# Cross attentions in key-chunk units of all sixteen heads, with projections between maxima and the first context handled in the stage ahead

**Profile.** How to read it: one execution, slowest core, us unless ns; L and a number is a source line. 1 busy time by engine, 2 the same in 40 slices (tenths; PEclk the granted TensorE clock), 3 DMA queues, 4 the chain that set the end, 5 groups by cost and what they waited for, 6 DMA issues and landing times.

```text
span 1115.3 us, 20083 instructions
## 1 busy us (share of the span) xinstructions
PE 885.7 (79%) x8128; PEld 784.9 (70%) x8128; DVE 562.4 (50%) x1127; ACT 344.3 (31%) x605; POOL 382.1 (34%) x227
## 2 busy tenths in 40 slices
PE   1797648878787687999956989886688888869994
PEld 1686637767666686999944877766467677658994
DVE  2467224444441153578668776532244554317886
ACT  1333312334332361532420211221234353313331
POOL 2112533445342331334024686964101020023340
PEclk9788765889865686999978999985658897558998
DMA  5000153344420211121000000010513341001110
GB/s 193 23 1 1 42 149 89 111 105 111 125 64 21 90 38 38 38 76 39 1 19 1 1 1 0 1 53 15 138 44 84 76 112 49 2 29 44 56 42 29
DMA packets 34870, 59.91 MB, mean 54 GB/s; under 512 B 5360, under 2 KB 27792, under 8 KB 33668
## 3 DMA queue, kind: packets, MB, share of 16 engines
q1 hardware_dynamic: 34250, 56.12, 17.7%
q10 hardware_dynamic: 542, 2.68, 0.7%
HBM read 35.16 MB, written 0.82 MB: 32 GB/s over the span
## 4 chain that ended last, share of the span: by engine, by line
PE 58%; DVE 14%; issue 9%; POOL 7%; DMA 5%; ACT 4%; SPq 2%; DVEq 0%; POOLq 0%; ACTq 0%
PE PB L1382 34%; PE PB L1585 5%; PE PB L1532 4%; PE PB L1804 4%; PE PB L1570 3%; PE PB L1785 2%; DMA mrows<-mask_dram 2%; PE PB L1564 2%; POOL vp L546 1%; POOL pens L463 1%; DVE xmx L1101 1%; SPq L273 1%; DVE kg L1266 1%; DMA wraw<-wx_dram 1%; DVE masked L1098 1%
## 5 line engine op out<-in xcount | busy, mean ns | idle before, releaser
L1532 PE MATMUL PB<-k,q 32*100 32x362 f32 x256 | 109.2, 467 | 29.9 <-DVE xmx L1098 20.7
L734 ACT ACTIVATE xp<-PB 128x800 f32<-128x800 f32 (+1 forms) x96 | 80.4, 838 | 161.6 <-PE PB L1570 161.4
L1098 DVE CUSTOM_DVE_ANT_0 masked<-PB,pen 100x361 f32<-100x361 f32 x128 | 65.6, 532 | 85.6 <-PE PB L1532 84.6
L1101 DVE TENSOR_REDUCE xmx<-PB 100x1 fp32r<-100x361 f32 x128 | 64.2, 529 | 74.7 <-PE PB L1532 73.2
L1532 PEld LDWEIGHTS PB<-k,q 32*100 32x100 f32 x256 | 48.5, 193 | 59.1 <-DVE xmx L1098 27.8
L1570 PE MATMUL PB<-q,k 32*128 32x100 f32 (+1 forms) x1536 | 86.1, 301 | 2.8 <-ACT xp L734 2.0
L1570 PEld LDWEIGHTS PB<-q,k 32*128 32x128 f32 (+1 forms) x1536 | 78.5, 225 | 6.0 <-ACT xp L734 2.4
L1198 DVE TENSOR_TENSOR hL<-h,hH 128x400 fp32r<-128x400 f32 x64 | 63.3, 1003 | 23.4 <-ACT hH L817 23.4
L1804 PE MATMUL PB<-a1pT,vp 100*128 100x100 f32 x512 | 65.6, 294 | 5.1 <-ACT a1pT L855 5.1
L546 POOL TENSOR_TENSOR vp<-a1v,rows 100x4096 f32<-100x4096 f32 x8 | 68.5, 8566 | 2.1 <-ACT a1v L846 2.1
L1804 PEld LDWEIGHTS PB<-a1pT,vp 100*128 100x128 f32 x512 | 64.3, 209 | 6.8 <-issue 3.6
(11 more groups left out here) (284 smaller groups left out, 2468.0 us busy)
## 6 DMA issues: line engine op xcount, KB each, us to landing
k<-ksH SPq DMA_DIRECT2D x64, 181.0 KB, 3.1
f0raw<-we_dram SPq DMA_DIRECT2D x8, 1024.0 KB, 5.0
craw<-ctxT_dram SPq DMA_DIRECT2D x16, 384.0 KB, 3.6
k<-ksL SPq DMA_DIRECT2D x32, 181.0 KB, 3.2
f1raw<-wf_dram SPq DMA_DIRECT2D x12, 384.0 KB, 3.2
mrows<-mask_dram SPq DMA_DIRECT2D x32, 142.2 KB
q<-qstH SPq DMA_DIRECT2D x32, 100.0 KB, 2.4
wraw<-wx_dram SPq DMA_DIRECT2D x5, 512.0 KB, 3.6
```

Source lines behind the costliest of these rows:

```text
L734: nc.scalar.activation(xa["p"][0:CHUNK[c], c, gp].rearrange("p j g q -> p j (g q)"), PB[0:CHUNK[c], 2:6, 0:200], ACT.Exp).then_inc(sem("x_ ...
L1098: ins = nc.vector.tensor_tensor_reduce(xa["masked"][:, h % 2], sc, xa["pen"][:, s % 3, 0:S2], 1.0, -3e38, ALU.add, ALU.max, at)
L1101: ins = nc.vector.tensor_reduce(at, sc, AX.X, ALU.max)
L1532: nc.tensor.matmul(PB[0:S, h % 2, 0:NK], xa["q1"][s // 2 % 2][rr, h // 4, s % 2], xa["k2"][s % 3][rr, h // 4], start=True, stop=True).then ...
```

**Timings so far.**

| what | value |
|---|---|
| median of three runs | 1122.75 us (1120.65 to 1128.53) |
| the profiled execution, its own time | 1117.07 us |
| its span | 1115.3 us |
| mean granted TensorE clock | 0.817 |
| busy: PE / weight load / VectorE / ScalarE / GpSimd | 79% / 70% / 50% / 31% / 34% |
| chain that ended last, share by engine | PE 58%, DVE 14%, issue 9%, POOL 7%, DMA 5% |

**Reference program.**

```python
def _L0_xattn_ref(query, key, value, mask, Wq, bq, Wk, bk, Wv, bv):
    ...
    q = _split_heads(query @ Wq.T + bq, B)
    k = _split_heads(key @ Wk.T + bk, B)
    v = _split_heads(value @ Wv.T + bv, B)
    scores = jnp.einsum('bhqd,bhkd->bhqk', q, k) / math.sqrt(HEAD_DIM)
    scores = jnp.where(mask[:, None, :, :] == 0, NEG_INF, scores)
    attn = jax.nn.softmax(scores, axis=-1)
    out = jnp.einsum('bhqk,bhkd->bhqd', attn, v)
    ...
x = _layernorm(x + _L0_attn_ref(x, ...), axis=-1)
x = _layernorm(x + _L0_xattn_ref(x, ctx_1024, ctx_1024, mask_BxSxS2_if1, ...), axis=-1)
...
x = _layernorm(x + _L1_attn_ref(x, ...), axis=-1)
x = _layernorm(x + _L1_xattn_ref(x, ctx_1024, ctx_1024, ...), axis=-1)
```

**Change tried.**

- The transposed scores run in three units (a key chunk, all 16 heads, 400 columns in each of four banks) instead of six of 200 columns. One exponential covers 1600 columns a partition instead of 800. `attend` is called once for each chunk.
- All sixteen maxima of a context are transposed and stored at once, by one DMA instead of two.
- In the prologue, only the second context's projections and the queries come first; the values of the third lie between the maxima of the first. In the loop, single projections stand between maxima.
- Keys and values of the first context, their splits, the fills of `k3`, `mrows` and `xv`, the turn tile and the first masks are issued in the last or first step of a0 (for x1: at the end of a1). The fills of `q1` are gone, those of `q2` go from GpSimd to VectorE, and buffers are placed so that nothing of them overlaps what a0 and a1 still use.
- Order on SyncE: mask rows of the next context come ahead of the wait for the maxima, and keys behind the maxima.

```diff
...
@@ -244,20 +247,19 @@
...
-                    def max_rows(s, gp):
-                        sp.wait_ge(sem("x_mr"), 2 * s + gp + 1)
-                        sp.dma_start(xa["q2"][s // 2 % 2][1::32, 2 * gp:2 * gp + 2, s % 2].bitcast(F32), xa["mr"][:, gp].bitcast(F32)).then_inc(sem(f"x_m{gp}"), 16)
+                    def max_rows(s):
+                        sp.wait_ge(sem("x_mr"), s + 1)
+                        sp.dma_start(xa["q2"][s // 2 % 2][1::32, :, s % 2].bitcast(F32), xa["mr"][:].bitcast(F32)).then_inc(sem("x_m"), 16)
 
                     contexts(s0)
-                sp.wait_ge(sem("x"), through(prev[l]))
-                if l in ("x0", "x1"):
-                    if l == "x0":
-                        masks(s0)
-                    contexts(s0 + 1)
-                    sp.wait_ge(sem("x_set"), SET[l])
-                    keys(s0)
-                    queries(0)
-                    if l == "x0":
+                    if l == "a1":
+                        load_weights("x1")
+                    if x == "x0":
+                        for s in range(3):
+                            masks(s)
                         sp.wait_ge(sem("x_mzero"), 1)
                         for j in range(4):
                             sp.dma_start(xa["mrows"][32 * j:32 * j + TURN, :, 0:S].bitcast(F32),
                                          cols_in[0:S, COLS["ident"]:COLS["ident"] + S].rearrange("(t i) q -> i t q", t=4)).then_inc(sem("x_traw"), 16)
+                        contexts(s0 + 1)
+                        mask_rows(0)
+                        keys(s0)
+                        mask_rows(1)
+                    else:
+                        contexts(s0 + 1)
+                if l in ("x0", "x1"):
+                    if l == "x1":
+                        keys(s0)
+                    queries(0)
                     contexts(s0 + 2)
-                    if l == "x0":
-                        masks(s0 + 1)
-                        mask_rows(0)
                     keys(s0 + 1)
                     queries(1)
-                    max_rows(s0, 0)
-                    if l == "x0":
-                        masks(s0 + 2)
-                        if LAYERS > 3:
-                            load_weights("a1", [0])
+                    max_rows(s0)
+                    if l == "x0" and LAYERS > 3:
+                        load_weights("a1", [0])
                     for s in range(s0, s0 + B):
                         t = s - s0
-                        max_rows(s, 1)
-                        if l == "x0" and t + 1 < B:
+                        if l == "x0" and 1 < t + 1 < B:
                             mask_rows(s + 1)
                         if t + 3 < B:
                             contexts(s + 3)
                         if t in (2, 4):
                             queries(t // 2 + 1)
+                        if l == "x0" and t + 3 < B:
+                            masks(s + 3)
+                        if t + 1 < B:
+                            max_rows(s + 1)
                         if t + 2 < B:
                             keys(s + 2)
-                        if t + 1 < B:
-                            max_rows(s + 1, 0)
-                        if l == "x0" and t + 3 < B:
-                            masks(s + 3)
                         if l == "x0" and LAYERS > 3 and t == 4:
                             load_weights("a1", [1])
                     if l == "x0" and LAYERS > 2:
...
@@ -438,6 +456,15 @@
                                 a0["rs"][:, b].unsqueeze(2).broadcast_to([S, A0_H, S]), ALU.mult).then_inc(sem("a_p"), 1)
                         if before is not None:
                             place(l, before)
+                        elif LAYERS > 1:
+                            for n in range(3):
+                                nc.gpsimd.memset(xa["k3"][n][:].bitcast(F32), 1.0).then_inc(sem("x_k3set"), 1)
+                            nc.gpsimd.memset(xa["mrows"][:], 0).then_inc(sem("x_mzero"), 1)
+                            nc.gpsimd.memset(xa["v"][:], 1.0).then_inc(sem("x_vset"), 1)
+                            split_context(0)
+                        if after is None and LAYERS > 1:
+                            split_context(1)
+                            penalty_rows(0)
 
                     pipeline(g, body)
                     norm(l, PAIRS - 1)
...
+                            nc.gpsimd.tensor_tensor(xa["xb"][:], xtok[:, 2 * n:2 * n + 2], xa["bo"][:].unsqueeze(1).broadcast_to([S, 2, D]), ALU.add).then_inc(sem("x_xb"), 1)
+
                     lower_queries(0)
...
-                        late = (t - 2) // 2 if l == "x0" and t >= 2 and t % 2 == 0 else (t - 3) // 2 if l == "x1" and t >= 3 and t % 2 else None
+                        even = (t - 2) // 2 if t >= 2 and t % 2 == 0 else None
                         if l == "x0":
-                            bias(s)
-                        if t + 2 < B:
-                            penalty(s + 2)
-                        if t + 1 < B:
-                            penalty_rows(s + 1)
-                        if late is not None:
-                            deviation(l, late)
-                            place(l, late)
-                        if l == "x1":
-                            bias(s)
+                            bias(t)
+                            if t + 1 < B:
+                                penalty_rows(s + 1)
+                            if 2 < t + 2 < B:
+                                penalty(s + 2)
+                            if even is not None:
+                                norm(l, even)
+                        else:
+                            if even is not None:
+                                bias(even)
+                            if even is not None and even:
+                                place(l, even - 1)
                         if t in (1, 3):
                             lower_queries((t + 3) // 2)
                         if t + 3 < B:
                             split_context(s + 3)
                         if l == "x0" and LAYERS > 3 and t in (3, 6):
                             split_weights("a1", [t // 4])
+                        if l == "x1" and t >= 3 and t % 2:
+                            deviation(l, (t - 3) // 2)
+                    if l == "x1":
+                        bias(PAIRS - 1)
+                        place(l, PAIRS - 2)
                     norm(l, PAIRS - 1)
                 if l == "f0":
...
+                    def exponentials(s, c):
+                        act.wait_ge(sem("x_sp"), 3 * s + c + 1)
                         if s > s0:
...
-                    def exponentials(s, n):
-                        gp, c = n // 3, n % 3
-                        act.wait_ge(sem("x_sp"), 6 * s + n + 1)
-                        if s > s0 and n == 0:
-                            act.wait_ge(sem("x_pv"), s)
-                        nc.scalar.activation(xa["p"][0:CHUNK[c], c, gp].rearrange("p j g q -> p j (g q)"), PB[0:CHUNK[c], 2:6, 0:200],
+                            act.wait_ge(sem("x_pv"), 3 * s - 2 + c)
...
@@ -1458,6 +1515,14 @@
                             pe.wait_ge(sem("a_v"), i + 1)
                             queries(after)
                             keys(after)
+                        elif LAYERS > 1:
+                            pe.wait_ge(sem("a_v"), i + 1)
+                            pe.wait_ge(sem("w_split"), pieces("x0"))
+                            for m in range(KH):
+                                context_keys(0, m, 4 + m)
+                            pe.wait_ge(sem("a0_res"), 2 * i)
+                            for c in range(3):
+                                context_values(0, c, 6 + c // 2)
                         for b in range(2):
                             pe.wait_ge(sem("a_p"), 2 * i + b + 1)
...
-                        for g in range(2):
-                            h = 8 * gp + 4 * g
-                            ins = nc.tensor.matmul(PB[0:4, 7, S * g:S * g + S], xa["mx"][:, s % 2, h:h + 4], identR[0:S, 0:S], start=True, stop=True)
+                    def max_rows(s):
+
+                        pe.wait_ge(sem("x_mx"), 16 * s + 16)
+                        free(0, "x_mr", s + 1)
+                        for gr in range(G4):
+                            ins = nc.tensor.matmul(PB[0:4, 0, S * gr:S * gr + S], xa["mx"][:, s % 2, 4 * gr:4 * gr + 4], identR[0:S, 0:S], start=True, stop=True)
...
+                    def scores(s, c, groups):
+
+                        size, slot = CHUNK[c], s // 2 % 2
                         kc = slice(P * c, P * c + size)
-                        if k == 0:
-                            if n == 0:
+                        if groups[0] == 0:
+                            if c == 0:
                                 pe.wait_ge(sem("x_k3"), 32 * (s + 1))
                                 pe.wait_ge(sem("x_q2"), 32 * (s // 2 + 1))
+                                pe.wait_ge(sem("x_m"), 16 * (s + 1))
```

(239 more changed lines are left out.)

338 lines of the change are left out of this document (176 added, 162 removed).

**Outcome.** Change in run time: +2.4%.

The change made the kernel slower: 1146.16 us median of four runs (1139.76 to 1155.59) against 1123.38 us (1120.65 to 1128.53), a ratio of 1.0244 with a 95% interval of 1.0186 to 1.0301. The profiled execution is the fastest of the four (granted clock 0.796; the other three had 0.774 to 0.785).

The account below looks back on a forecast made before the run. It took TensorE as nearly always busy in both cross attention loops, waiting on serial chains in prologues and some x0 contexts. Terms 20 - 4 + 15 - 4 + 12 + 6 = 45 us, 40 kept, gave 1083 us, range 1062 to 1108.

Parts of the forecast that it names:

- The prologues: Ahead of both cross attentions' loops: earlier projections and fills gain 20 us in x0, 15 in x1, less 4 each in a0, a1.
- The mask rows: In the cross attentions' loops: transfer and penalty operation, issued ahead of the maxima, leave the chain, about 4 us in three contexts, 12.
- The three units: In both cross attentions: three score units for six shorten the last context's chain and final values product, 3 us a stage, 6.
- The rival in the prediction: Fills delay a0's probabilities; single store and 1600-column exponential stop TensorE 3.5 us in sixteen contexts: 1133 us, no separate chance.
- The step that failed: In both cross attentions' loops: TensorE nearly always busy, waiting for a serial chain once in many contexts of x0.
- The clock: Over the whole sum: denser work meets a lower clock, so 40 us of the 45 are kept.

**Why the prediction was wrong.**

The prediction was 1083 us, faster by 40; the change measured 1146.2 us, slower by 2.4%.

**The prologues.** It was said that x0's prologue gains 20 us and x1's 15, and that a0 and a1 pay 4 each. The profiles show 11.7 and 9.9 gained, and no payment: a0 from its first `latL` to its last tail took 88.1 us in place of 92.0, and x0's end to a1's last tail 397.5 in place of 403.4. The direction was right and the sizes too large. What is left ahead of x0's first penalty matmul was estimated at 27 us and measured 34.0. The estimate left out the third context: its values stand between the maxima of the first, and its load (3.83 us in the chain) stands in the queue behind six copies of queries, so TensorE waits 4.2 us for that context's split after four of the sixteen maxima. (The chain's first maximum before is at 159.73 us, not 160.89; the sum doesn't use it.)

**The start of a0.** This was not in the sum at all. The wait for the bias loads, 15.11 us of VectorE, was moved from in front of a0 to its end, and a0 ends 19.3 us earlier. That this wait is the cause is read from the traces, not run apart. Prologues and start together are 46.8 us with what a1 gained, more than the 27 that were counted.

**The mask rows.** They were to fall off the chain for 12 us. They did leave the chain. But their penalty operation on GpSimd, 5.11 us, now falls on the residual addition of VectorE, which stretched from 0.42 to as much as 3.29 us. With the penalty started only behind the addition the kernel took 1132.1 us, 1.4% less than the change's 1146.2. So about as much as that term was given back.

**The three units.** They were to bring 6 us. With the keys' place mended and all units coarse, both loops take 359.8 us where the kernel before takes 358.8: no gain of the loops can be seen. At the end of x1 a new wait of 4.0 us, for the norm of the pair before, was put ahead of the last outputs, and the stretch from the last product to the end grew by 5.7 us, where the last context's chain was to get shorter. What the units alone bring was not run apart, and the stretched addition (up to 4.25 us) is still in the kernel with the keys first. The rival in the prediction, the store of all maxima and the 1600-column exponential stopping TensorE 3.5 us in every context, did not come either: TensorE waits 2.9 us in all for the store and 0.6 us for the exponentials. Nor was a0 held up by what GpSimd does in it: TensorE's wait for a0's probabilities fell from 7.9 to 4.5 us.

**The step that failed.** The prediction took TensorE as nearly always busy in both loops (it was busy for 81% and 86% of them) and the loops as shortened by everything that was moved; it put nothing in the sum for the time at which the keys of the context after next land, though the change puts their copies behind the maxima. Before, both halves of the keys are projected by the fourth of six units, and their copies are hidden behind two more. The change projects the second half behind the last unit and puts the six copies behind the store of the maxima. From that projection to the landing it is 8.4 us (1.95 us of projection, two splits of 0.6 us, three issues of 0.6 us, 3.16 us to land), and the next context begins with the matmul that needs them. TensorE waited 51.4 us for them, in 12 of the 16 contexts, and the two loops grew from 358.8 to 422.6 us.

That the keys come late is the main cause of the slower kernel, and it is shown from both sides. With the keys projected first, the values behind them and the copies ahead of the store, the changed kernel took 1079.1 us, 67 us less, and no wait for the keys' copies was left. With the kernel before untouched but for the late second half of the keys, projected behind the last unit and copied behind the store, it took 1183.2 us, 64 us more; besides 28.0 us of waits for the copies it has 16.6 for PSUM banks that the splits of the keys have to free. Moving the projection to the middle of the context alone gave 1153.7 us, since the in-order queue still held the copies behind the maxima. Moving the copies ahead of the store as well gave 1127.9 us: the wait for the keys fell to 7.8 us, the waits for the store rose from 2.9 to 9.8, and the clock in the loops stayed at 0.64.

**The clock.** The loops lost 63.8 us, of which 37.7 are longer busy time: the granted clock in them fell from 0.77 and 0.76 to 0.63 and 0.67. With the same waits filled by 240 useless matmuls the kernel took 1130.1 us, about 16 us less. The prediction took off 5 us because denser work would meet a lower clock. No run shows that; with the waits filled, TensorE had more work and less idle time, and the clock in the loops rose to 0.69 and 0.77. So these 16 us come from the idle time. The rest of the lower clock is open: even with the keys first it is 0.71 and 0.69, below that of the kernel before. And with the keys in the middle x1's loop had no idle time of TensorE longer than 2.3 us and the busy share of the kernel before, 86%, yet a clock of 0.64 where that kernel had 0.76.

The number 1083 is nearly met by the kernel with the keys first (1079.1), but by luck and not by its sum: the gain there is the start of a0 and the prologues, and nothing of the loops.

**What to carry to other kernels.**

When work is spread in a software-pipelined loop, order it by the length of what follows it: what goes through splits, an in-order queue and a landing goes first, what ends in one copy goes last. Look at the queue too, since a copy that is ready waits behind one that is not. And read every hunk for a wait that changes its place: by the traces a single moved wait gave 15 us here, and another cost 4.

**What the runs showed of the hardware.**

**A short idle time costs more than itself.** Windows of the kernel after, in x0 (us, busy of PE, PEld, DVE, ACT, POOL, PEclk, DMA share, GB/s):

```profile
228.00:230.00 2.00, 0.00 (x0) 0.00 (x0) 0.44 (x2) 0.50 (x1) 1.43 (x1) 1.00 0.95 230
230.00:232.00 2.00, 0.35 (x2) 0.24 (x2) 0.00 (x0) 0.00 (x0) 1.06 (x2) 0.53 0.93 284
232.00:234.00 2.00, 2.00 (x30) 1.96 (x29) 1.00 (x4) 0.00 (x0) 0.00 (x0) 0.50 0.43 103
...
240.00:242.00 2.00, 2.00 (x13) 1.64 (x16) 0.71 (x5) 0.60 (x1) 2.00 (x1) 0.50 0.02 5
242.00:244.00 2.00, 2.00 (x34) 2.00 (x32) 1.93 (x6) 0.00 (x0) 2.00 (x1) 0.56 0.00 0
```

TensorE waits 4.5 us for the keys, until 231.65 us. During the wait the clock falls from 1.00 (2.4 GHz) to 0.50 (1.2 GHz): the window from 230 us has 0.53, with TensorE at work only in its last 0.35 us. It stays at the lower level for some 12 us in which TensorE is busy nearly without a gap. The Trainium skill describes this in TensorE: Matmul & The Clock Gate, section "HAM oscillation — how this bites in real kernels": a loop that waits for a DMA in every turn begins every turn at the low clock. The trace agrees for the wait shown. Here 20 added matmuls in each of the twelve waits shortened the kernel by 1.4%.

**VectorE's addition stretched by GpSimd.** GpSimd's and VectorE's timelines of the kernel after at 206 us:

```profile
205.77 5.11 POOL L440 TENSOR_SCALAR pens<-mrows 128x1456 fp32r<-128x1456 int32 x1 [6.83 <-DMA mrows<-mask_dram]
```

```profile
207.84 0.42 DVE L1154 TENSOR_TENSOR res<-PB,xrl 100x256 f32<-100x256 f32 x1
208.30 1.75 DVE L1159 TENSOR_TENSOR res<-res,xb 100x256 f32<-100x256 f32 x1
```

Under the same GpSimd operation the product that reads PSUM and SBUF keeps its 0.42 us, and the addition of two SBUF operands goes on until about 0.8 us before GpSimd's end. The Trainium skill, SBUF — State Buffer, section "SBUF: two separate sides", says that a VectorE operation with two SBUF inputs and a GpSimd operation that reads SBUF lock each other out for a whole instruction. The trace agrees as to which of the two operations is stretched; GpSimd's own 5.11 us did not change, and its end in the profile is only rough.
